# A two-layer gated block on one core: the first layer's pipeline one stage deeper and its steps in another order

## The diff under test

An item's norm of x and its turned context move into a new stage `n`, one period ahead of stage `a`. The mixer's products, sums, peaks and exponentials stand at the start of the period. The first scores of both halves come together, with the first two query products behind them; VectorE's maxima follow each other without mixer steps or the second residual between them. The mask is added by one matmul that repeats it, where there was one for each block. The norm of the first residual moves from VectorE to ScalarE, with scale and shift made on GpSimd. The first convolution tap comes after the copy of the first half's queries.

```diff
         def pipeline(eng, period, between):
-            period(0, None, None, None)
+            period(0, None, None, None, None)
+            period(1, 0, None, None, None)
             between()
-            period(1, 0, None, None)
-            period(2, 1, 0, None)
-            with eng.Fori(0, B - 3) as it:
-                period(it + 3, it + 2, it + 1, it)
+            period(2, 1, 0, None, None)
+            period(3, 2, 1, 0, None)
+            with eng.Fori(0, B - 4) as it:
+                period(it + 4, it + 3, it + 2, it + 1, it)
...
             def x1_power(s):
...
+                pool.wait_ge(x1_rstd, done(s, 2, 0))
+                nc.gpsimd.tensor_tensor(shift1[:, :], spread[1][:, 2, :], rstd[1][:, 1, :], ALU.mult).then_inc(x1_rstd, 1)
...
-            def period(a, r, s, e):      # GpSimd
-                work(a, x_power)
+            def period(n, a, r, s, e):
...
                 work(r, rope_add, 1)
+                work(a, x1_power)
+                work(n, x_power)
                 work(r, low_parts, 0)
-                work(a, x1_power)
...
+            def x1_norm(s):              # ScalarE
+                act.wait_ge(x1_rstd, done(s, 2, 1))
+                for ch in range(CH):
+                    last = nc.scalar.activation(un[:, ch, :], chunk(x1, s, ch), ACT.Identity,
+                                                scale=rstd[1][:, 1, ch:ch + 1], bias=shift1[:, ch:ch + 1])
+                last.then_inc(un_done, 1)
...
                 work(r, conv_input)
                 work(s, queries_turned, 0)
+                work(r, first_tap)
                 work(s, queries_turned, 1)
-                work(a, ctx_turned)
                 work(s, keys_turned, 0)
+                work(a, channel_exp)
                 work(s, keys_turned, 1)
-                work(a, x_norm)
...
                 work(s, probs_exp, 0, 1)
+                work(a, mix_turned)
                 work(s, probs_exp, 1, 1)
-                work(a, mix_turned)
...
                 work(r, high_parts, 0)
+                work(a, x1_norm)
                 work(r, high_parts, 1)
+                work(n, ctx_turned)
+                work(n, x_norm)
                 work(r, values)
...
-            def x1_norm(s):              # VectorE
-                dve.wait_ge(x1_rstd, done(s))
-                for ch in range(CH):
-                    last = nc.vector.tensor_scalar(un[:, ch, :], chunk(x1, s, ch), mv[1][:, ch, 0:1],
-                                                   rstd[1][:, 1, ch:ch + 1], ALU.subtract, ALU.mult)
-                last.then_inc(un_done, 1)
...
-                work(a, x_stats)
+                work(a, channel_sums)
+                work(a, channel_peaks)
                 work(r, conv_taps)
+                work(e, residual2)
+                work(e, x2_stats)
                 work(s, peaks, 0, 0)
                 work(s, peaks, 1, 0)
-                work(e, residual2)
-                work(e, x2_stats)
                 work(s, peaks, 0, 1)
                 work(s, peaks, 1, 1)
-                work(a, channel_sums)
                 work(s, peaks, 0, 2)
                 work(s, peaks, 1, 2)
-                work(a, channel_peaks)
                 work(r, rotate, 0)
                 work(a, channel_softmax)
-                work(r, rotate, 1)
                 work(a, channel_mix)
                 work(e, choice)
+                work(r, rotate, 1)
+                work(a, shift_split)
                 work(e, residual3)
-                work(a, shift_split)
                 work(a, residual1)
                 work(a, x1_stats)
+                work(n, x_stats)
                 work(e, slots)
-                work(a, x1_norm)
                 work(s, normalise, 0)
                 work(s, normalise, 1)
...
-                    for j, i in enumerate(pairs):      # TensorE, scores; scores_T the same with maskTb
-                        nc.tensor.matmul(ps_att[half][:, par, j * w + w - P:(j + 1) * w], identb, maskb, start=j == 0, stop=False,
-                                         skip_group_check=True)
+                    nc.tensor.matmul(ps_att[half][:, par, :].rearrange("p (j n) -> p j n", n=w)[:, :, w - P:w], identb,
+                                     maskb.unsqueeze(1).to_broadcast([P, len(pairs), P]), start=True, stop=False, skip_group_check=True)
...
                 work(r, turn_x1)
                 work(s, turn_queries, 0)
-                work(a, turn_ctx)
+                work(a, channel_scores)
                 work(s, turn_queries, 1)
                 work(s, turn_keys, 0)
+                work(e, project)
                 work(s, turn_keys, 1)
-                work(e, project)
                 work(s, scores, 0, 0)
+                work(s, scores, 1, 0)
                 work(r, qkv, 0)
-                work(s, scores, 1, 0)
+                work(r, qkv, 1)
                 work(s, scores, 0, 1)
-                work(a, channel_scores)
                 work(s, scores, 1, 1)
+                work(e, turn_u2)
                 work(s, scores, 0, 2)
                 work(s, scores, 1, 2)
-                work(e, turn_u2)
+                work(e, router)
                 work(s, turn_peaks, 0)
-                work(r, qkv, 1)
-                work(e, router)
                 work(s, turn_peaks, 1)
-                work(r, qkv, 2)
                 work(s, scores_T, 0, 0)
                 work(s, scores_T, 1, 0)
+                work(r, qkv, 2)
...
                 work(s, outputs, 0)
+                work(n, turn_ctx)
                 work(s, outputs, 1)
```

More of the change, by code:

```diff
@@ L195, in attention_layer @@
         mv = [sb(f"mv{n}", [P, CH, 2]) for n in range(3)]
-        spread = [sb(f"spread{n}", [P, 2, CH]) for n in range(3)]
+        spread = [sb(f"spread{n}", [P, 3, CH]) for n in range(3)]
+        shift1 = sb("shift1", [P, CH])
         rstd = [sb(f"rstd{n}", [P, 2, CH]) for n in range(3)]
@@ L289, in pipeline @@
         def pipeline(eng, period, between):
-            period(0, None, None, None)
+            period(0, None, None, None, None)
+            period(1, 0, None, None, None)
             between()
-            period(1, 0, None, None)
-            period(2, 1, 0, None)
-            with eng.Fori(0, B - 3) as it:
-                period(it + 3, it + 2, it + 1, it)
-            period(None, B - 1, B - 2, B - 3)
-            period(None, None, B - 1, B - 2)
-            period(None, None, None, B - 1)
+            period(2, 1, 0, None, None)
+            period(3, 2, 1, 0, None)
+            with eng.Fori(0, B - 4) as it:
+                period(it + 4, it + 3, it + 2, it + 1, it)
+            period(None, B - 1, B - 2, B - 3, B - 4)
+            period(None, None, B - 1, B - 2, B - 3)
+            period(None, None, None, B - 1, B - 2)
+            period(None, None, None, None, B - 1)
         @block.sync
@@ L414, in x1_power @@
                 nc.gpsimd.tensor_tensor(rstd[1][:, :, :].rearrange("p a c -> p (a c)"),
-                                        spread[1][:, :, :].rearrange("p a c -> p (a c)"), minus_half[:, 0:2 * CH],
+                                        spread[1][:, 0:2, :].rearrange("p a c -> p (a c)"), minus_half[:, 0:2 * CH],
                                         ALU.pow).then_inc(x1_rstd, 1)
+                pool.wait_ge(x1_rstd, done(s, 2, 0))
+                nc.gpsimd.tensor_tensor(shift1[:, :], spread[1][:, 2, :], rstd[1][:, 1, :], ALU.mult).then_inc(x1_rstd, 1)
             def first_norm(s):
-                pool.wait_ge(x1_rstd, done(s))
+                pool.wait_ge(x1_rstd, done(s, 2, 1))
                 nc.gpsimd.tensor_tensor(ratio[:, 0, :], spread[1][:, 1, :], rstd[1][:, 1, :], ALU.mult).then_inc(ratio_step, 1)
@@ L522, in conv_input, with first_tap @@
                 last.then_inc(hT_done, 1)
+            def first_tap(s):
                 act.wait_ge(hT_done, done(s))
@@ L591, in u2_turned, with period @@
                 last.then_inc(h2T_done, 1)
-            def period(a, r, s, e):
+            def period(n, a, r, s, e):
                 work(r, conv_input)
                 work(s, queries_turned, 0)
+                work(r, first_tap)
                 work(s, queries_turned, 1)
-                work(a, ctx_turned)
                 work(s, keys_turned, 0)
+                work(a, channel_exp)
                 work(s, keys_turned, 1)
-                work(a, x_norm)
                 work(e, x2_norm)
@@ L604, in period @@
                 work(s, peaks_turned, 0)
-                work(a, channel_exp)
                 work(s, peaks_turned, 1)
@@ L747, in x1_stats @@
                 plus_eps(1)
+                nc.vector.tensor_scalar(spread[1][:, 2, :], mv[1][:, :, 0], -1.0, None, ALU.mult)
                 nc.vector.tensor_scalar(spread[1][:, 1, :], mv[1][:, :, 1], 1.0 + EPS, EPS * EPS, ALU.mult, ALU.add).then_inc(x1_step, 1)
-            def x1_norm(s):
-                dve.wait_ge(x1_rstd, done(s))
-                for ch in range(CH):
```

(8 more changed lines are left out.)

## The program it belongs to

```python
x = x + tanh(g_xattn[0]) * channel_attention(layernorm(x), ctx, ctx, ...)   # "mixer": 4 heads over channels
x = x + tanh(g_ffn[0]) * L0_ffn(layernorm(x), ...)
...
def L0_ffn(x, ...):
    x = x + attn(x, ...)          # 16 heads of 16, causal
    x = x + moe(x, ...)           # the row's best of 4 experts
def attn(x, ...):
    h = layernorm(x, ln_w, ln_b)
    h = depthwise_conv(h, conv_w)             # 3 taps over rows
    q, k, v = split(h @ attn_w, 3)
    q = q * cos + rotate_half(q) * sin        # k the same
    scores = where(causal, einsum('bqhd,bkhd->bhqk', q, k) / sqrt(D), -1e30)
    return (softmax(scores) @ v) @ proj_w
```

## Where the time went without the edit

| | |
|---|---|
| median of 3 runs | 898.28 us (887.95 to 901.12) |
| profiled execution | 898.25 us, span 896.3 us |
| mean granted TensorE clock | 0.879 |
| busy, whole span | PE 703.9 us (79%), DVE 524.5 (59%), ACT 305.8 (34%), POOL 259.4 (29%) |
| 183 to 225 us, one steady period | PE 35.91 us busy, DVE 31.39, ACT 20.98, POOL 12.96, clock 0.84 |
| 40 to 420 us, waits of PE in the scores for DVE's maxima | 17.6 us, 13 times |
| same, in turning queries for DVE's outputs | 15.2 us, 13 times |

### One profiled run, no edit

The page is one execution under the profiler, slowest core; times in us unless marked ns, Lnnn a source line. Parts: engine busy times, 40 slices in busy tenths (PEclk is TensorE's granted clock), DMA queues, the critical chain, the costliest instruction groups (busy, mean ns, idle before and its releaser), DMA issues. The chain is left out here.

```text
span 896.3 us, 15745 instructions
## 1 busy us (share of the span) xinstructions
PE 703.9 (79%) x5320; PEld 565.0 (63%) x5321; DVE 524.5 (59%) x1165; ACT 305.8 (34%) x520; POOL 259.4 (29%) x276
## 2 busy tenths in 40 slices
PE   0234888888888888889328999999894789999996
PEld 0123666676767666667217888888773667777764
DVE  0446668786868676643376744444642477777652
ACT  1112263726272726344031222222111344444431
POOL 2023032423232323121165600003524544444210
PEclk9996698979796988895659999999995799999998
DMA  3880000000004000000049501006600011111000
GB/s 83 288 272 12 24 14 13 25 12 23 12 23 152 12 0 12 1 14 7 12 117 300 208 30 35 23 23 203 212 14 29 24 28 38 40 36 36 24 12 23
DMA packets 50818, 55.23 MB, mean 62 GB/s; under 512 B 19264, under 2 KB 46816, under 8 KB 48992
## 3 DMA queue, kind: packets, MB, share of 16 engines
q1 hardware_dynamic: 43584, 31.70, 11.6%
q0 software_dynamic: 7200, 23.07, 7.7%
HBM read 39.30 MB, written 15.47 MB: 61 GB/s over the span
## 5 line engine op out<-in xcount | busy, mean ns | idle before, releaser
L791 DVE TENSOR_REDUCE qs<-ps_att 128x4 fp32r<-128x1024 f32 (+1 forms) x48 | 57.5, 1223 | 37.9 <-PE ps_att L993 37.1
L1487 PE MATMUL eps<-high_w,ehT_high 128*128 x152 | 63.6, 418 | 15.0 <-DVE ehT_low L1427 10.9
L1435 DVE TENSOR_TENSOR act_rows<-act_rows,eps 128x512 f32<-128x512 f32 x38 | 26.1, 688 | 77.6 <-PE eps L1489 61.0
L1489 PE MATMUL eps<-high_w,ehT_low 128*128 x152 | 62.2, 409 | 0.0
L1488 PE MATMUL eps<-low_w,ehT_high 128*128 x152 | 61.9, 407 | 0.0
L898 PE MATMUL ps_att<-identr,qs 128*128 128x128 f32 x256 | 34.0, 293 | 24.3 <-DVE yT L800 15.2
L566 ACT ACTIVATE probs<-ps_att 128x1024 f32<-128x1024 f32 x48 | 47.6, 1021 | 15.5 <-PE ps_att L1016 14.9
L1248 POOL TENSOR_TENSOR low_w<-raw_w,high_w 128x1024 fp32r<-128x1024 f32 x18 | 42.7, 2403 | 31.7 <-DMA raw_w<-in_L_ffn_expert_wv 17.4
L898 PEld LDWEIGHTS ps_att<-identr,qs 128*128 128x128 f32 x256 | 30.6, 167 | 29.6 <-DVE qs L791 11.3
L1356 ACT ACTIVATE act_rows<-eps 128x512 f32<-128x512 f32 x38 | 22.8, 599 | 73.0 <-PE eps L1489 72.9
L434 POOL TENSOR_TENSOR qk<-rope_a,rope_b 128x512 f32<-128x512 f32 x16 | 21.2, 1326 | 85.5 <-DVE rope_b L781 85.5
(11 more groups left out here) (321 smaller groups left out, 1990.0 us busy)
## 6 DMA issues: line engine op xcount, KB each, us to landing
slots<-zeros SPq DMA_DIRECT2D x1, 8576.0 KB, 32.6
high_w<-in_L_ffn_expert_wv POOLq DMA_DIRECT2D x6, 1024.0 KB, 9.4
raw_w<-in_L_ffn_expert_wv POOLq DMA_DIRECT2D x6, 1024.0 KB, 13.6
high_w<-in_L_ffn_expert_proj POOLq DMA_DIRECT2D x3, 1024.0 KB, 7.3
raw_w<-in_L_ffn_expert_proj POOLq DMA_DIRECT2D x3, 1024.0 KB, 9.3
rows<-slots SPq DMA_DIRECT2D x19, 128.0 KB, 2.1
slots<-out_rows SPq DMA_DIRECT2D x19, 128.0 KB, 1.7
ctx_in<-in_ctx SPq DMA_DIRECT2D x8, 256.0 KB, 2.7
```

Of the source, the lines that this page charges most:

```text
L791: nc.vector.tensor_reduce(minus, ps_att[half][:, :, :].rearrange("p b (i k) -> p b i k", k=w), AX.X, ALU.max, negate=True).then_inc(s_max[ ...
L1487: nc.tensor.matmul(to, hT_high[lane][:, cc, :], high_w[:, these], start=cc == 0, stop=False)
L1489: last = nc.tensor.matmul(to, hT_low[lane][:, cc, :], high_w[:, these], start=False, stop=cc == CC - 1)
```

## Forecast, written ahead of the run

TensorE was taken to set the pace of the first layer's loop, 43.7 us a period. From 898.3 us, 26 us came off over seven periods (about 3.8 each) and 3 us were added for the fill: 875 us, range 857 to 893.

## On the chip

Run time went down by 4.2%.

The changed kernel takes 857.37 us (median of 4 runs, 853.0 to 860.68), the kernel before 897.01 us (887.95 to 901.12). The ratio is 0.9582, with a 95% interval of 0.952 to 0.9644: 4.2% faster, some 40 us. The forecast was 875 us, 857 to 893, faster.

What follows compares the result with a forecast made beforehand.

Steps and rivals of the forecast that it cites:

- The waits: TensorE's steady period, scores and turn: 5.2 us of handshake waits with VectorE go, some 1.5 to 2 us of new waits come.
- The number of periods: First layer's loop over eight items: a net gain of about 3.8 us a period, counted over seven periods as 26 us.
- The norm on ScalarE: Turn of the period: moving the first residual's 1.49 us norm off VectorE stops it delaying the normalising that queries wait for.
- The masks: Scores on TensorE: a repeated mask saves an estimated 0.05 us for each of twelve groups, 0.6 us a period.
- The fill: Pipeline start: second item's context turn delays the first item's convolution input by about 8 us; charged at 3 us.
- the mixer's head start: In the fill: the second item's mixer is ahead by then, so the roughly 8 us delay is charged at only 3 us.
- The rival: Turn: bunched ScalarE work delays queries and keys about 4 us a period, giving 903 us; chance of over 2% slower 0.07.

## Looking back

### Why the prediction was right in direction and too small

**Main cause.** The kernel is faster because TensorE, which sets the pace of the first layer, waits far less for VectorE in the middle and at the end of each item's period; that gave 17.1 us less idle time in five steady periods, and, as the granted clock fell to half in two of them and not in all five, 16.2 us less busy time for nearly the same work. With 2.46 us of VectorE work put back per item into the middle of the period, all else as changed, the whole gain was gone: 895.0 us against 857.4, 38 us for 19.7 us of work.

**The waits.** The prediction took 5.2 us of waits a period off and gave 2 us back for new ones, 3.2 us in all. TensorE's idle time fell by 3.4 us a period (17.1 over five). In the traces the four waits of 2.04, 1.01, 1.29 and 0.88 us became 0.20, none, 0.42 and none, and the waits for ScalarE and for the convolution grew by some 1 us a period. These waits and their size were right.

**The step that failed: what a wait is worth.** The sum took each wait at its own length, and had no term for the clock. The steady periods fell by 6.7 us each, from 44.0 to 37.4, of which 3.2 us are clock. The trace of the kernel before held it: four mask products took 0.60 us behind the wait of 2.04 us, and 0.40 us ahead of it. The granted clock in the five steady periods, 0.81 to 0.92, meant half clock for 7 to 17 us of each; after, three of them have 1.00 and two 0.91. That the waits on VectorE cost the clock, and not the old order or the number of matmuls, is shown: with 1.23 us of VectorE work per item put back into the changed kernel the time rose by 26 us and the clock of all five was 0.84 to 0.88, with 2.7 us more idle time and 16.8 us more busy time; with the masks as single matmuls again the time rose by 2.5 us only. The Trainium skill, TensorE: Matmul & The Clock Gate, "What's actually happening", says that half rate is the default state and activity releases it. The traces agree: behind the wait of 2.04 us the clock was 0.50, and it came back to 1.00 after some 13 us of work.

**The number of periods.** The prediction counted seven. Scores are made in eight, and the two last, which have no mixer at all, gained 15.3 us (79.3 us to 64.0): 6.2 us of idle time and 9.1 us of busy time. The first of the eight gave nothing in the profiled execution; it went from 41.9 to 43.5 us, at a clock of 0.76 before and 0.68 after, though TensorE was idle 2.3 us less. That is not fixed by the change: with the masks as single matmuls this period took 39.1 us at 0.83.

**The norm on ScalarE.** The prediction said that the norm on VectorE, ahead of the normalising of the outputs, makes the turn of the queries wait. That was right. With the norm alone back on VectorE the kernel took 875.2 us, some 18 us more, for 1.5 to 1.7 us in each of eight items. Over the five steady periods that is 6.8 us of idle and 7.6 us of busy time, as the clock then fell in all five. It fell some 20 us behind the added waits: that the norm's place costs the clock is shown, but not how.

**The masks.** The prediction gave one repeating mask matmul in place of several a gain of 0.6 us a period. With single masks the kernel took 859.9 us, a ratio of 0.9616 against 0.9582 with overlapping intervals: a difference under what could be measured. A group of eight blocks takes 0.54 us as eight matmuls and 0.53 us as two, so here TensorE's time went with the columns and not with the number of matmuls. The Trainium skill, TensorE: Matmul & The Clock Gate, "Back-to-back issue gap", puts the part of an isolated matmul's gap that doesn't depend on its columns at 2.5 ns at full clock; six fewer would be 15 ns by it, an estimate, and the traces show 10 ns.

**The fill.** The fill, the time until the pipeline is full, was charged with 3 us and cost 8.9 us. The prediction saw the mechanism, the turn of the second item's context ahead of the first item's convolution and its wait of 7 us, but took the mixer's head start as worth most of it back. The wait became 15.7 us, since TensorE came to it earlier and the transfer, queued behind 8.6 MB of zeros, landed no sooner. The split of the weights, which stands behind that context in ScalarE's list, came later too: TensorE waited another 6.6 us. With that context loaded ahead of the zeros the kernel took 846.3 us, 11 us less. The seven periods in place of eight and the fill nearly cancel: eight periods at 3.8 us and a fill of 8.9 us would have given 877 us, beside the 875 us forecast. The measured 857.4 us lie just inside the range, whose low end is 857; no term of the sum leads there, so that is luck. The Trainium skill, DMA: Bandwidth & Descriptors, "Queues, rings and completion order", says that an issuing engine's transfers share its rings and are taken in ring order; the trace agrees: this context took 29.9 us to land, at 61.1 us, behind the zeros at 60.3 us, and the median of all eight contexts is 2.7 us.

**The rival.** The feared case was ScalarE's bunched work delaying queries and keys by 4 us. It did not come: ScalarE stood idle for 3.6 us before the norm, and TensorE waits at most 0.43 us for a copy of turned queries in a steady period.

**What each part is worth.** The order in the scores alone, on the kernel before, took 871.9 us, 25 us less. What keeps it from the full gain is, by its trace, that ScalarE's mixer exponential came late and TensorE waited up to 2.4 us for the copy behind it, besides the waits at the turn, which stayed. In the changed kernel, with the deeper stage and the norm on ScalarE, these waits are at most 0.43 and 0.5 us in a steady period. The parts don't add up singly: 25 us for the order and 18 us for the norm leave the deeper stage near zero after its dearer fill, but neither it nor the new places of the projection and the first convolution tap were tried alone.

What stays open: 4.2 us of the two profiled executions lie in the unchanged later layers, where the clock was 0.92 and 0.95 before and 0.94 and 0.96 after. No run here tells whether that is more than the spread of the runs, which is some 8 us for the changed kernel. And why the half clock comes in the first and fourth steady period of the changed kernel and not in the others was not tried. It comes there behind waits of 0.2 to 0.4 us that the other periods have too, and with the masks as single matmuls it came in the first, third and fourth. So a gain read for a single period holds for that execution only. Nor was it tried whether a wait's length, its place or the length of the whole period decides: with VectorE work put back, all of them changed.

### What to carry to other kernels

Where TensorE sets the pace, price a wait not at its length alone: look at the granted clock in slices behind it, and add the work that then runs at half clock. Here 17.1 us of waits in the steady periods brought 33.3 us, about twice their length, and VectorE work put back cost 1.9 and 2.7 times its own length. Take such waits out by giving TensorE work that is ready, and by putting on every engine's list what it waits for ahead of what others wait for; an order that moves one engine's step must be followed through the lists of the others, or the wait only changes its owner. A deeper pipeline starts new transfers in the fill: check what they queue behind.

### What the runs showed of the hardware

- A short wait lost as much clock as a longer one. With 1.23 us of VectorE work added per item the five steady periods had a clock of 0.84 to 0.88, with 2.46 us the same, and without 1.00 in three of five. The longest waits in the first case were only some 0.85 us in the trace, with two of 0.26 and 0.30 us ahead of them; in the second they were 2.0 us.
- What half clock costs here: over the five steady periods of the kernel before, half clock lasted 61 us (from the granted clocks, twice what is missing to 1.00 times the length), over those of the changed kernel 14 us, and TensorE was busy 16.2 us less: 0.34 us for each microsecond at half. With 1.23 and 2.46 us of VectorE work added to the changed kernel it was 0.41 and 0.40 us. The products of the scores took 0.50 us for four at full clock and 0.79 us at half.
